# A gated delta net with a feed-forward part: gate logits kept in PSUM, and a new order of all engines' work

## What was changed

The bias is laid out for both tiles in `zbias` (two more small loads) and added by a first matmul of the ZB step, the identity times `zbias`, into the accumulation of the logits. DVE's step ZBr is gone. The logits stay in their ring bank: ScalarE takes the absolute value from there and writes one exponential back into it, and DVE makes the gates from the bank, which it gives back at the end of ZBg. The list ORDER is another one throughout (its first and last lines are shown); all its steps but ZBr are kept, with the same offsets.

```diff
-NW_FIRST, NW_LATE = 9, 8
+NW_FIRST, NW_LATE = 11, 8
 ORDER = (
-    ("QK", 0, 1), ("ZB", 0, 1), ("ZBr", 0, 1), ("VT", 3, 0), ("QK", 1, 1), ("VT", 2, 0), ("VP", 0, 1),
-    ("QKr", 0, 1), ("QKt", 0, 1), ("ZBe", 0, 1), ("ZBg", 0, 1), ("DDg", 0, 1), ("QK", 2, 1), ("VPr", 0, 1),
-    ("KW", 2, 0), ("VPt", 0, 1), ("KW", 3, 0), ("DDg", 1, 1), ("VTr", 3, 0), ("VT", 4, 0), ("QKr", 1, 1),
-    ("KW", 1, 0), ("GC", 0, 1), ("VTr", 2, 0), ("QKr", 2, 1), ("QKt", 1, 1), ("VT", 5, 0), ("QK", 3, 1),
-    ("DDg", 2, 1), ("GCr", 0, 1), ("QKs", 0, 1), ("QKr", 3, 1), ("VTr", 5, 0), ("XR", 0, 0), ("QKs", 1, 1),
-    ("QKt", 2, 1), ("VP", 1, 1), ("VPr", 1, 1), ("QKs", 2, 1), ("KW", 0, 0), ("VTr", 4, 0), ("QKt", 3, 1),
-    ("VPt", 1, 1), ("QK", 4, 1), ("QT", 0, 1), ("QKs", 3, 1), ("QKr", 4, 1), ("QTr", 0, 1), ("QKt", 4, 1),
-    ("QT", 1, 1), ("DD", 0, 1), ("QK", 5, 1), ("DD", 1, 1), ("QN", 0, 1), ("QTr", 1, 1), ("DD", 2, 1),
-    ("VP", 2, 1), ("DDr", 0, 1), ("QKr", 5, 1), ("QT", 2, 1), ("QT", 3, 1), ("DDr", 1, 1), ("QN", 1, 1),
-    ("DDr", 2, 1), ("DDg", 3, 1), ("VPr", 2, 1), ("DD", 3, 1), ("QKt", 5, 1), ("QTr", 2, 1), ("DDr", 3, 1),
-    ("QTr", 3, 1), ("VPt", 2, 1), ("SSr", 0, 1), ("MY", 0, 0), ("MY", 1, 0), ("GR", 0, 1), ("CJ", 0, 1),
-    ("MYr", 0, 0), ("MZ", 0, 0), ("QKs", 4, 1), ("MYr", 1, 0), ("GRr", 0, 1), ("GRr", 1, 1), ("MZr", 0, 0),
...
-    ("WO", 3, 0), ("FETCH", 0, 1), ("HQ", 3, 1), ("OT", 5, 0), ("HT", 0, 1), ("OTr", 4, 0), ("VPt", 5, 1),
-    ("VTr", 0, 1), ("OTr", 5, 0), ("WO", 4, 0), ("HTr", 0, 1), ("HT", 1, 1), ("VPs", 4, 1), ("HTr", 1, 1),
-    ("VPs", 5, 1), ("WO", 5, 0), ("YOr", 0, 0),
+    ("QK", 0, 1), ("ZB", 0, 1), ("QKr", 0, 1), ("VP", 0, 1), ("ZBe", 0, 1), ("VPr", 0, 1), ("QKt", 0, 1),
+    ("VT", 3, 0), ("KW", 3, 0), ("ZBg", 0, 1), ("VT", 2, 0), ("VTr", 2, 0), ("VPt", 0, 1), ("DDg", 0, 1),
+    ("VT", 5, 0), ("VTr", 5, 0), ("QK", 1, 1), ("GC", 0, 1), ("QKr", 1, 1), ("VTr", 3, 0), ("QKt", 1, 1),
+    ("QK", 2, 1), ("QK", 3, 1), ("VP", 1, 1), ("QK", 4, 1), ("VT", 4, 0), ("QKr", 2, 1), ("GCr", 0, 1),
+    ("QKr", 3, 1), ("KW", 0, 0), ("QKs", 0, 1), ("KW", 1, 0), ("QKt", 2, 1), ("QKs", 1, 1), ("QKr", 4, 1),
+    ("VTr", 4, 0), ("QKt", 3, 1), ("QT", 0, 1), ("QKs", 2, 1), ("QTr", 0, 1), ("QKt", 4, 1), ("KW", 2, 0),
+    ("QKs", 3, 1), ("DDg", 1, 1), ("DDg", 2, 1), ("QT", 1, 1), ("QTr", 1, 1), ("QK", 5, 1), ("DDg", 3, 1),
+    ("QN", 0, 1), ("DD", 0, 1), ("QN", 1, 1), ("VPr", 1, 1), ("DD", 1, 1), ("DD", 2, 1), ("QKr", 5, 1),
+    ("DDr", 0, 1), ("DDr", 1, 1), ("VP", 2, 1), ("VPr", 2, 1), ("QT", 2, 1), ("DDr", 2, 1), ("QKt", 5, 1),
+    ("DD", 3, 1), ("QTr", 2, 1), ("SSr", 0, 1), ("DDr", 3, 1), ("QT", 3, 1), ("MY", 0, 0), ("QTr", 3, 1),
+    ("MYr", 0, 0), ("VPt", 1, 1), ("GR", 0, 1), ("QKs", 4, 1), ("VPt", 2, 1), ("MY", 1, 0), ("CJ", 0, 1),
+    ("MZ", 0, 0), ("MYr", 1, 0), ("MZr", 0, 0), ("MY", 2, 0), ("QN", 2, 1), ("GRr", 0, 1), ("GRr", 1, 1),
...
+    ("WO", 3, 0), ("OT", 5, 0), ("LN2", 0, 2), ("LANEP", 7, 1), ("VT", 0, 1), ("OTr", 4, 0), ("VPt", 5, 1),
+    ("OTr", 5, 0), ("TSTORE", 0, 1), ("STORE", 0, 1), ("TFETCH", 0, 1), ("VTr", 0, 1), ("HT", 0, 1), ("XN", 0, 2),
+    ("XNr", 0, 2), ("HTr", 0, 1), ("FETCH", 0, 1), ("WO", 4, 0), ("HT", 1, 1), ("WO", 5, 0), ("VPs", 5, 1),
+    ("YOr", 0, 0), ("HTr", 1, 1),
 )
@@ -82,7 +82,7 @@
 
 
 
-READER = {"QK": "QKt", "VP": "VPt", "GP": "OG", ("FU", 1): "FUm"}
+READER = {"ZB": "ZBg", "QK": "QKt", "VP": "VPt", "GP": "OG", ("FU", 1): "FUm"}
 
 
 def reader_of(kind, a, j):
@@ -147,7 +147,7 @@
         wg = sb("wg", [P, VD])
         wo = sb("wo", [P, NH, P])
         wzb = sb("wzb", [P, 2 * NH])
-        zbias = sb("zbias", [P, 2 * NH])
+        zbias = sb("zbias", [P, NT, 2 * NH])
         negA = sb("negA", [P, NH])
         gw = sb("gw", [P, 1])
         wgu = sb("wgu", [P, 2, I])
@@ -170,13 +170,9 @@
         mv = sb("mv", [P, NT, 2])
         veps = sb("veps", [P, NT])
         rstd = sb("rstd", [P, NT])
-        z = sb("z", [P, NT, 2 * NH])
         nabs = sb("nabs", [P, NT, NH])
         ez = sb("ez", [P, NT, NH])
         lz = sb("lz", [P, NT, NH])
-        eb = sb("eb", [P, NT, NH])
-        sp = sb("sp", [P, NT, NH])
-        eb1 = sb("eb1", [P, NT, NH])
         beta = sb("beta", [P, NT, NH])
         g = sb("g", [P, NT, NH])
         eR = sb("eR", [P, NU])
@@ -248,7 +244,6 @@
         s_var = sem("variance")
         s_rstd = sem("rstd")
         s_xn = sem("xn_ready")
-        s_z = sem("z_ready")
         s_ez = sem("exps_of_z")
         s_g = sem("g_ready")
         s_gm = sem("gm_ready")
@@ -413,8 +408,9 @@
                 sp.dma_start(wzb[:, NH:2 * NH], Wb).then_inc(s_wload, 16)
                 for n, c in enumerate((conv_k, conv_q)):
                     sp.dma_start(ckq[:, n, :, :], c.rearrange("(p c) t -> c p t", c=P)).then_inc(s_wload, 16)
-                sp.dma_start(zbias[:, 0:NH], dt_bias.partition_broadcast(P)).then_inc(s_wload, 16)
-                sp.dma_start(zbias[:, NH:2 * NH], b_b.partition_broadcast(P)).then_inc(s_wload, 16)
+                for t in range(NT):
+                    sp.dma_start(zbias[:, t, 0:NH], dt_bias.partition_broadcast(P)).then_inc(s_wload, 16)
+                    sp.dma_start(zbias[:, t, NH:2 * NH], b_b.partition_broadcast(P)).then_inc(s_wload, 16)
                 sp.dma_start(negA[:, :], A_log.partition_broadcast(P)).then_inc(s_wload, 16)
                 sp.dma_start(wv[:, :], Wv).then_inc(s_wval, 16)
                 sp.dma_start(cvv[:, :, :], conv_v.rearrange("(h c) t -> c h t", c=P)).then_inc(s_wval, 16)
@@ -630,10 +626,12 @@
                             act.wait_ge(full("GP", 5), rv(i - 2, "GP", 5))
                         nc.scalar.activation(xnT[:, par(), :], b[:, 0:T], ACT.Copy).then_inc(read("XN", 0), 1)
                     if kind == "ZBe":
-                        act.wait_ge(s_z, cnt(i, 1, 1))
+                        act.wait_ge(full("ZB", 0), rv(i, "ZB", 0))
+                        zb = bank("ZB", 0)[:, 0:4 * NH].rearrange("p (t n) -> p t n", t=NT)
                         nc.scalar.preload_act_table_set("natural_log_exp_and_others")
-                        nc.scalar.activation(eb[:, :, :], z[:, :, NH:], ACT.Exp, scale=-1.0)
-                        link(nc.scalar.activation(ez[:, :, :], nabs[:, :, :], ACT.Exp))
+                        link(nc.scalar.activation(nabs[:, :, :], zb[:, :, 0:NH], ACT.Abs))
+                        nc.scalar.activation(zb[:, :, NH:], zb[:, :, NH:], ACT.Exp, scale=-1.0)
+                        link(nc.scalar.activation(ez[:, :, :], nabs[:, :, :], ACT.Exp, scale=-1.0))
                         nc.scalar.activation(lz[:, :, :], ez[:, :, :], ACT.Ln, bias=1.0).then_inc(s_ez, 1)
                     if kind == "GC":
                         nc.scalar.activation(eG2[:, par(), :], b[:, 0:NU], ACT.Exp)
@@ -886,28 +884,22 @@
                             ins = nc.vector.tensor_scalar(xn[:, t, :], xin[:, t, :], mv[:, t, 0:1], rstd[:, t:t + 1],
                                                           ALU.subtract, ALU.mult)
                         ins.then_inc(s_xn, 1)
-                    if kind == "ZBr":
+                    if kind == "ZBg":
                         if zero(i):
                             dve.wait_ge(s_wload, 16 * NW_FIRST)
                             dve.wait_ge(s_seta, 1)
                             link(nc.vector.tensor_scalar(negA[:, :], negA[:, :], -1.0, None, ALU.mult))
-                        dve.wait_ge(full("ZB", 0), rv(i, "ZB", 0))
-                        link(nc.vector.tensor_tensor(z[:, :, :], b[:, 0:4 * NH].rearrange("p (t n) -> p t n", t=NT),
-                                                     bc(zbias[:, :], 1, NT), ALU.add))
+                        dve.wait_ge(s_ez, cnt(i, 1, 1))
+                        zb = bank("ZB", 0)[:, 0:4 * NH].rearrange("p (t n) -> p t n", t=NT)
+
+                        link(nc.vector.scalar_tensor_tensor(zb[:, :, 0:NH], zb[:, :, 0:NH], 0.0, lz[:, :, :],
+                                                            ALU.max, ALU.add))
+                        link(nc.vector.tensor_tensor(g[:, :, :], zb[:, :, 0:NH], bc(negA[:, :], 1, NT), ALU.mult))
+                        dve.sem_inc(s_g, 1)
+
+                        link(nc.vector.tensor_scalar(zb[:, :, NH:], zb[:, :, NH:], 1.0, None, ALU.add))
+                        link(nc.vector.reciprocal(beta[:, :, :], zb[:, :, NH:]))
                         dve.sem_inc(read("ZB", 0), 1)
-                        link(nc.vector.tensor_scalar(nabs[:, :, :].bitcast(U32), z[:, :, 0:NH].bitcast(U32), 0x80000000, None,
-                                                     ALU.bitwise_or))
-                        dve.sem_inc(s_z, 1)
-                    if kind == "ZBg":
-                        dve.wait_ge(s_ez, cnt(i, 1, 1))
-
-                        link(nc.vector.scalar_tensor_tensor(sp[:, :, :], z[:, :, 0:NH], 0.0, lz[:, :, :],
-                                                            ALU.max, ALU.add))
```

(33 more changed lines are left out.)

## The program it belongs to

```python
def _gated_delta_net(hidden_states, Wq, Wk, Wv, Wg, Wo, ...):     # NH, DK, DV = 12, 64, 128
    q = silu(causal_depthwise_conv(hidden_states @ Wq, conv_q))   # k with Wk, v with Wv
    ...
    gk = -jnp.exp(A_log) * jax.nn.softplus(hidden_states @ Wgk + dt_bias)
    beta = jax.nn.sigmoid(hidden_states @ Wb + b_b)
    ...
    def step(S, inp):
        qt, kt, vt, bt, gt = inp
        S = S * jnp.exp(gt)[..., None, None]
        delta = (vt - jnp.einsum('bhk,bhkv->bhv', kt, S)) * bt[..., None]
        S = S + jnp.einsum('bhk,bhv->bhkv', kt, delta)
        return (S, jnp.einsum('bhk,bhkv->bhv', qt, S))
    ...

def reference(...):
    xn = _layernorm(x, axis=-1)
    return x + _gated_delta_net(xn, ...) + _ffn(xn, ...)
```

## Baseline

| what | value |
|---|---|
| time, median of 3 | 2772.42 us (2771.46 to 2773.45) |
| the profiled execution's time | 2775.6 us |
| its span in the profile | 2773.9 us |
| TensorE matmul busy | 2598.6 us (94%), 25679 instructions |
| TensorE weight load busy | 2068.7 us (75%) |
| DVE busy | 2396.9 us (86%), 6817 instructions |
| ScalarE busy | 2274.7 us (82%), 7010 instructions |
| GpSimd busy | 1610.1 us (58%) |
| chain that ended last | PE 62%, DVE 32%, issue 3%, ACT 2%, POOL 1% |

### Its profile

The page is one execution under the profiler, slowest core; times in us unless marked ns, Lnnn a source line. Parts: engine busy times, 40 slices in busy tenths (PEclk is TensorE's granted clock), DMA queues, the critical chain, the costliest instruction groups (busy, mean ns, idle before and its releaser), DMA issues.

```text
span 2773.9 us, 73848 instructions
## 1 busy us (share of the span) xinstructions
PE 2598.6 (94%) x25679; PEld 2068.7 (75%) x25679; DVE 2396.9 (86%) x6817; ACT 2274.7 (82%) x7010; POOL 1610.1 (58%) x2418
## 2 busy tenths in 40 slices
PE   5799999999999999999999999999999999999987
PEld 3578777778777778777778777778777777777776
DVE  7888889888889888989888999888999888899862
ACT  4688888888888888888888888888888888888874
POOL 3666555665556665556665556665556665556660
PEclk8899999999999999999999999999999999999997
DMA  2110111110111111111111111101111101111101
GB/s 70 25 38 14 39 39 39 27 32 19 39 39 33 33 26 25 39 39 31 35 23 29 39 39 30 36 23 29 39 39 27 38 20 31 39 39 27 37 15 24
DMA packets 319326, 90.30 MB, mean 33 GB/s; under 512 B 283056, under 2 KB 310000, under 8 KB 318960
## 3 DMA queue, kind: packets, MB, share of 16 engines
q1 hardware_dynamic: 318960, 85.59, 15.0%
HBM read 46.76 MB, written 38.80 MB: 31 GB/s over the span
## 4 chain that ended last, share of the span: by engine, by line
PE 62%; DVE 32%; issue 3%; ACT 2%; POOL 1%; DMA 0%; SPq 0%; DVEq 0%; POOLq 0%; ACTq 0%
DVE KQ L864 14%; DVE vc L864 7%; PE bank_o L1285 6%; PE ring L1320 5%; PE ring L1144 5%; PE bank_e L1255 4%; PE ring L1177 4%; PE ring L1085 3%; PE bank_e L1267 3%; PE bank_e L1262 3%; PE bank_o L1291 3%; PE bank_e L1271 3%; PE ring L1189 3%; PE ring L1119 3%; PE ring L1303 3%
## 5 line engine op out<-in xcount | busy, mean ns | idle before, releaser
L567 POOL TENSOR_TENSOR laneA<-laneA,laneT 96x30 f32<-96x30 f32 (+14 forms) x960 | 504.6, 526 | 75.3
L564 POOL TENSOR_TENSOR laneT<-laneA 96x30 f32<-96x30 f32 (+14 forms) x960 | 483.8, 504 | 68.0
L864 DVE SCALAR_TENSOR_TENSOR vc<-ring,cvv,vc 128x255 f32<-128x255 f32 (+2 forms) x1152 | 464.8, 471 | 1.2
L864 DVE SCALAR_TENSOR_TENSOR KQ<-ring,ckq,KQ 128x255 f32<-128x255 f32 (+2 forms) x1152 | 459.4, 472 | 4.7
L552 POOL TENSOR_TENSOR sqk<-sse,phalf 128x8 f32<-128x8 f32 x96 | 157.4, 1640 | 436.8 <-DVE sse L934 436.8
L959 DVE SCALAR_TENSOR_TENSOR UP<-ring,cj,gm 128x256 f32<-128x256 f32 x768 | 314.7, 476 | 5.0 <-PE ring L1144 2.5
L1004 DVE SCALAR_TENSOR_TENSOR V<-bank_o,eG,V 128x128 f32<-128x128 f32 x384 | 133.9, 349 | 208.2 <-PE bank_o L1291 124.0
L577 POOL TENSOR_TENSOR rO<-ov,mhalf 128x8 f32<-128x8 f32 x96 | 173.8, 1810 | 180.9 <-DVE ov L1015 180.9
L763 ACT ACTIVATE junk<-V 128x128 f32<-128x128 f32 x768 | 231.0, 307 | 21.5 <-DVE V L1010 9.9
L1119 PE MATMUL ring<-gm,mgt 128*128 128x512 f32 x384 | 200.4, 604 | 46.6 <-ACT V L688 44.3
L1285 PE MATMUL bank_o<-Sb,KQ 128*128 128x128 f32 x1536 | 239.7, 279 | 1.1 <-DVE V L1010 1.0
(11 more groups left out here) (161 smaller groups left out, 7679.0 us busy)
## 6 DMA issues: line engine op xcount, KB each, us to landing
to_lanes<-UP SPq DMA_DIRECT2D x128, 96.0 KB, 2.8
laneA<-to_lanes SPq DMA_DIRECT2D x32, 384.0 KB, 3.2
from_lanes<-laneA SPq DMA_DIRECT2D x32, 384.0 KB, 3.0
UP<-from_lanes SPq DMA_DIRECT2D x128, 96.0 KB, 3.0
turned_lanes<-laneX SPq DMA_DIRECT2D x32, 288.0 KB
N<-turned_lanes SPq DMA_DIRECT2D x96, 96.0 KB, 2.7
xin<-_attn_hidden_states_dram SPq DMA_DIRECT2D x32, 128.0 KB, 2.5
xres<-_attn_hidden_states_dram SPq DMA_DIRECT2D x32, 128.0 KB, 2.6
```

Of the source, the lines that this page charges most:

```text
L564: link(nc.gpsimd.tensor_tensor(t, A[:, 0:m, j:j + 1].broadcast_to([LANES, m, n]), A[:, j:j + 1, j + 1:BLK].broadcast_to([LANES, m, n]), AL ...
L567: link(nc.gpsimd.tensor_tensor(w, w, t, ALU.add))
L864: ins = nc.vector.scalar_tensor_tensor(acc[:, n, s:T], src[:, n * T:n * T + T - s], wt(n)[:, TAPS - 1 - s:TAPS - s], acc[:, n, s:T], ALU.m ...
```

## Expected

The prediction took TensorE, nearly full, as the bound: -26 us from its waits, -3 net from the order, +8 for the bias matmul, +1 for loads, so -20 us and 2752 us, range 2715 to 2790.

## Timing with the edit

The edit saved 1.4% of the run time.

The kernel after takes 2732.24 us (median of 4 executions, 2730.7 to 2732.96), the kernel before 2771.94 us beside it. The ratio is 0.9856 with a 95% interval of 0.9843 to 0.9868: 39.7 us less, where 20 were forecast. The profiled execution took 2730.7 us, its span 2728.9 us. The mean granted clock of TensorE over the whole execution is 0.985 before and 0.984 after, so the clock has no part in the difference.

A forecast was written before the change was run, and what follows sets the result against it.

The forecast's parts named there:

- the order: The reordered instruction list: TensorE does value work while the gates are made, less new ring waits; -3 us net.
- DVE's savings: DVE's 0.81 us a sequence at the gates, expected to give back 26 us at most of TensorE's two waits.
- TensorE's 96%: TensorE in the steady part, claimed nearly full: busy 565.35 us of 588.00, idle 3.2 us a sequence.
- the charge of +8 us for the bias matmul: The added bias matmul on TensorE, the fullest engine: about 0.26 us a sequence, 8 us in all.
- the removal of DVE's two gate operations: Between L895 and the tap chain on DVE: frees 0.81 us a sequence, plus the wait for ZB ahead.
- 75.4 us of TensorE's waits: TensorE's waits before decay matmul L1119 (44.3 us) and gates' cumulative sum L1113 (31.1 us), blamed on late bank emptying.

## Review

### Why the direction was right and the size was not

**The main cause.** The time fell by 39.7 us (2771.94 to 2732.24) mostly because of the new order. With the new gate code and the old order the kernel takes 2754.46 us (16.4 less than the kernel before beside it, 10 to 17 by the interval); the new order on top brings 22.2 us more. With the old gate code the new order alone brings 29.8 us (2741.02). The prediction gave the order -3 us, beside waits of which DVE's savings were to give back 26. The failed step is that term of the sum: the order was priced as a remainder, though the diff replaced all of it.

**What bounds the kernel.** The prediction read TensorE's 96% as the limit. It isn't for the first 24 us of a sequence: there DVE does tap chains (the multiply-adds of the causal convolutions, 2.4 us each) without a pause and TensorE has slack, filled in part by matmuls that nobody reads. Taking those fillers out of the kernel after, 2.9 us of TensorE a sequence, leaves 2735.32 us and the same 82.0 us for a typical sequence. So the charge of +8 us for the bias matmul was wrong: without that matmul the kernel takes 2732.28 us, the same. A matmul is priced by the stretch it stands in, not by the engine's share of the whole.

**DVE's two operations.** The prediction had the removal of DVE's two gate operations free 0.81 us a sequence, and counted all of the 26 us that this can give at most. The mechanism was right. With these two operations removed, the rest of the gates still through SBUF and the old order the kernel takes 2757.04 us beside 2773.27, 16 us less. It is less than 26, since without them DVE still waits for ScalarE, which makes the first tap of each chain: its first tap chain starts 0.92 us behind the logits' projection instead of 1.35, so only 0.43 of the 0.81 us comes through. DVE leaves the gates 0.65 us earlier in all, and the other 0.22 us is luck: the gate product g takes 0.18 us there instead of 0.53, as the GpSimd operation that it meets is about to end. Under the new order the same step seems to be worth nothing (2741.26 against 2741.02 us): the tap chain starts 0.32 us earlier, and 0.21 us of it goes to longer meetings with GpSimd.

**What the prediction left out.** It took the gates' remaining operations on DVE to last as long as before. They got shorter: g from 0.53 to 0.18 us, the +1 (of beta, one over one plus an exponential) from 0.46 to 0.19, since in SBUF they end only with a GpSimd operation that was running when they started, and on the PSUM bank they don't. Putting them back through SBUF costs the kernel after 9.0 us (2741.26), but only 0 to 3 us under the old order (2757.04 against 2754.46, on two chips). The new order with the old gate code also shifts these meetings (g 0.18, +1 0.29, softplus 0.40 us), and 0.44 us a sequence of its gain is there. That is one reason why 16.4 and 29.8 don't add up to 39.7: both get rid of part of the same waiting.

**What the order does.** One piece is shown: TensorE must wait for DVE's last value tap chain to free a bank for the products of keys and queries, and the new order does a step of small products in that wait instead of behind it. With this step moved back the kernel takes 2740.24 us, 8.0 more. The other 14 us are not tied to single steps, and their cause stays open. Neither half of the list carries them: beside their own kernels before, the new order up to the block products (the 64 by 64 products that start TensorE's part) alone gives 23.0 us (2750.33), the new order behind them alone 12.7 (2760.67), no more than the old list throughout with its 16.4. Two things go with the new order and may be parts of the 14 us, read from the traces only and not tried by themselves: the old order's wait of 0.3 us a sequence ahead of the transposes of the outputs is gone, and the end of the run, behind the last sequence's gate logits, takes 160.8 us instead of 166.5 with the new gates and the old order.

**The waits named in the prediction.** The prediction measured the possible gain by 75.4 us of TensorE's waits, ahead of the decay matmul and of the gates' cumulative sum. They are gone, but they were no measure of the gain: with the new gates and the old order 1.6 us a sequence of them stay (10.9 us in seven sequences) and the kernel is still 16 us faster. They lay where TensorE had slack, and what the chain saw was DVE's work.

### What to carry to other kernels

Cut a pipelined iteration into the parts that different engines lead, with the chain of waits in order of time, and price each term in the part where it stands; filler matmuls on a "96% busy" TensorE can mark slack: take them out and see. When an instruction order is replaced as a whole, it is a term of its own with a wide range, not a remainder, and it doesn't divide into halves, since buffers are handed on across the cut. Small DVE operations on SBUF that start while GpSimd is at work cost as much as what they meet: keep their operands in PSUM, or put them where GpSimd is idle.

### What the runs showed of the hardware

- A DVE product of 128x24 f32 with both inputs in SBUF took 0.18 us alone and 0.55 us where a GpSimd operation was running when it started, ending 0.04 us behind it. Where both started together it took 0.18 us too. A `tensor_scalar` in SBUF took 0.18 us alone and 1.06 us beside GpSimd's 1.05 us product of 128x512. The same operations on a PSUM bank took 0.18 to 0.19 us in every sequence.
- Taking load off GpSimd can lengthen such an operation: without GpSimd's lane products the +1 rose from 0.46 to 1.06 us, since the product that it met then started at once and is longer.
- Filler matmuls were worth no more than 3 us in one order (2735.32 us without, 2732.24 with) and 18 us in another (2830.84 without, 2812.76 with), where the mean granted clock fell to 0.98 without them.
